# The low halves of ten weight pieces, moved on VectorE from the middle of a step to its end

## Chip, cores and metric

One Trainium2 chip, all 8 cores. Each core works on its own 8 of the 64 batch items, and no core talks to another. The metric is device microseconds of the slowest core. Engines are called PE (TensorE), DVE (VectorE), ACT (ScalarE), POOL (GpSimd) and SP (SyncE, which only issues DMAs here).

## The reference, cut to what matters

Two attention layers over `x` (64, 128, 384) with an additive bias `adj` (64, 128, 128), the second with a feed-forward block:

```
x = layernorm(x + L0(x, adj))      # 12 heads of 32
x = layernorm(x + L1(x, adj))      # 8 heads of 48, then a feed-forward block
L0: q, k, v = x@Wq.T, x@Wk.T, x@Wv.T + bv;  a = softmax(q@k.T * 384**-0.5 + adj);  (a@v)@Wo.T + bo
L1: q, k, v with biases; a = softmax(q@k.T * 48**-0.5 + adj); x = rms(x + (a@v)@wo + bo)
    x = rms(x + silu(x@w1 + b1)@w2 + b2)       # 384 -> 1536 -> 384
```

## The kernel before, in words

**Split operands.** PE multiplies fp32r operands. For precision every operand is split into a high half (fp32r) and a low half (what is left), and each product is made of three matmuls: high by high, high by low, low by high. For a weight piece ACT writes the high half (`high_w`, L647, `act.activation(... Copy)` from the fp32 buffer `stage`), and DVE the low half (`low_w`, L817, one `scalar_tensor_tensor` of 128x1152 that reads `stage` and the high half, both in SBUF, and writes SBUF). `stage` has two areas; a new piece may be loaded by SP only once the low half of the piece that lay there before is taken (`STAGED_BEFORE`, L353), and PE may use a piece once `w_low` counts it.

**Steps.** The attention of the 8 items in layer 0 and again in layer 1 makes 16 steps, n = 0 to 15, and four phases of four items. In step n the engines work on neighbouring items, each engine in a fixed order written by hand:

- PE: X transposes (L431, only at the start of a phase: steps 5 and 9), scores of item n+1 (L483), projections due in the middle, output projection of item n-1 (L526), more projections (K and Q: L446, V: L443), transposes of the probabilities of item n (L496), more projections, attention times V of item n (L510, L516).
- DVE: low halves of X (L846), `add_adjacency(n+1)` (L864: twelve or eight 128x128 pieces, the bias added and the row maximum taken), `residual(n-1)` (L898) and `moments(n-1)` (L902, L904), evacuations of projections (V: L835 or L837 and L839; K and Q: L846 or L848), **`low_w` of one piece**, more evacuations, `largest(n+1)` (L873, layer 0 only), `weigh(n+1)` (L881, L885: reciprocals of the row sums), more evacuations, `low_o(n)` (L890: the low half of the attention output).
- ACT: exponentials of item n+1 (L675) in two batches, copies of the transposed probabilities `pT` (L687), high halves of projections (L659, L661), `high_o(n)` (L694), and then `high_w` of a piece.
- POOL: `finish(n-1)` (the layer norm's end, L1095 to L1101 in layer 0; L1106 to L1115 in layer 1), `normalise(n+1)` (L1084: the probabilities times 1/sum, in three or two pieces of 128x512), `add_bo(n+1)` (L1077).

So an item goes PE scores, DVE bias, ACT exponentials, DVE `weigh`, POOL `normalise`, PE transposes, ACT copies, PE attention, ACT `high_o`, DVE `low_o`, PE output, DVE `residual` and `moments`, POOL `finish`. `finish` of items 3, 7 and 11 lets PE transpose the new x for the next phase.

Ten pieces go through the code that is changed. `SPLIT_AT` gives the step after which ACT takes the high half; DVE takes the low half one step later: K1 in step 3, Q1 in 4, V1 in 5, O1 in 6, w10 in 8, w11 in 10, w12 in 11, w13 in 12, w20 in 14, w23 in 15. PE first needs them at steps 5, 6, 7, 9, 13 (w10), 14 (w11), and in the feed-forward block (the rest).

Of the kernel before, what the change touches and what calls it, by code (L numbers as in the profile page):

```python
# [101 lines left out]
def build(nc, x, x_turned, adj_in, q0, k0, v0, bv0, o0, bo0, q1, bq1, k1, bk1, v1, bv1, o1, bo1,  # L102
# [13 lines left out]
    with ExitStack() as ctx:  # L116
# [193 lines left out]
        def last_use(kind, ph):  # L310
# [10 lines left out]
        SPLIT_AT = {2: ["K1"], 3: ["Q1"], 4: ["V1"], 5: ["O1"], 7: ["w10"], 9: ["w11"], 10: ["w12"],  # L321
                    11: ["w13"], 13: ["w20"], 14: ["w23"]}
# [20 lines left out]
        def _(sp):  # L343
            def load_w(name):
                staged, src, _, _ = pieces[name]
                if name in STAGED_BEFORE:

                    before = STAGED_BEFORE[name]
                    if before in W2_LATE:
                        sp.wait_ge(w2_low, W2_LATE.index(before) + 1)  # L350
                    else:
                        sp.wait_ge(w_low, W_NO[before])
                sp.dma_start(staged, src).then_inc(w_loaded[name], 16)  # L353
# [286 lines left out]
        def _(act):  # L640
            def high_w(name):

                staged, _, dst, scale = pieces[name]
                act.wait_ge(w_loaded[name], 16)
                if name in FREED:
                    act.wait_ge(*FREED[name])
                act.activation(dst[:, HIGH], staged, ACT.Copy, scale=scale).then_inc(w_high, 1)  # L647
# [162 lines left out]
        def _(dve):  # L810
            dve.memset(minus_half[:, :], -0.5).then_inc(half_made, 1)

            def low_w(name):

                staged, _, dst, scale = pieces[name]
                dve.wait_ge(w_high, W_NO[name])
                dve.scalar_tensor_tensor(out=dst[:, LOW], in0=staged, scalar=scale, in1=dst[:, HIGH].bitcast(F32),  # L817
                                         op0=ALU.mult, op1=ALU.subtract).then_inc(w_low, 1)
# [6 lines left out]
            def evacuate(kind, ph, i):  # L825
                u = USE_NO[(kind, ph, i)]
                src = j_bank[:, u % JB, :]
                L = layers[ph // GROUPS]
                if kind == "V":
                    dve.wait_ge(j_ready, u + 1)  # L830
                    if ph == GROUPS:

                        dve.memset(v_tail[i][:, :, 16:48], 0.0).then_inc(v_padded, 1)
                    if L is layer0:
                        op = dve.tensor_tensor(v[:, i, 0:D], src[:, 0:D], L.bv[:, :], ALU.add)  # L835
                    else:
                        dve.tensor_tensor(v[:, i, 0:2 * P], src[:, 0:2 * P], L.bv[:, 0:2 * P], ALU.add)  # L837
                        for a in range(2):
                            op = dve.tensor_tensor(v_tail[i][:, :, a * 48:a * 48 + 16],  # L839
                                                   src[:, 2 * P:D].rearrange("p (j a d) -> p j a d", a=2, d=16)[:, :, a, :],  # L840
                                                   L.bv[:, 2 * P:D].rearrange("p (j a d) -> p j a d", a=2, d=16)[:, :, a, :], ALU.add)
                else:
                    dve.wait_ge(high_done, HIGH_NO[(kind, ph, i)] + 1)
                    hi = rows_of(kind, ph, HIGH, i).bitcast(F32)
                    if kind == "X" or L is layer0:
                        op = dve.tensor_tensor(rows_of(kind, ph, LOW, i), src, hi, ALU.subtract)  # L846
                    else:
                        op = dve.scalar_tensor_tensor(out=rows_of(kind, ph, LOW, i), in0=src, in1=hi, op0=ALU.add, op1=ALU.subtract,  # L848
                                                      scalar=(bqs_c if kind == "Q" else bk_c)[:, i:i + 1])
                op.then_inc(j_done, 1)  # L850

            def add_adjacency(n):
                L = of(n)
                if n < N and n % G == 0:
                    dve.wait_ge(adj_loaded[n // G], 16)
                at_least(dve, abs_done, min(n, N))
                for e in range(L.heads):
                    j, c = divmod(e, L.nb)
                    h = c * HB + j
                    if c == 0:  # L860

                        at_least(dve, exp_done, SB * (n - 1) + j + 1 if n > 0 else 0)
                        dve.wait_ge(s_ready, SB * n + j + 1)
                    op = dve.tensor_tensor_reduce(out=scores[:, h, :], in0=s_bank[:, j, c * P:(c + 1) * P],  # L864
                                                  in1=adj[:, n % N, :], scale=-1.0, scalar=HIGHEST, op0=ALU.add,
                                                  op1=ALU.min, accum_out=neg_max[:, n % 2, h:h + 1])
                    if c == L.nb - 1:
                        op.then_inc(s_read, 1)

            def largest(n):  # L870

                dve.wait_ge(s_read, SB * (n + 1))
                dve.tensor_reduce(row_abs[:, n % 2, :], scores[:, :, :], AX.X, ALU.max,  # L873
                                  apply_absolute_value=True).then_inc(abs_done, 1)

            def weigh(n):

                L = of(n)
                dve.wait_ge(exp_done, SB * (n + 1))
                dst = inv_sum if L is layer0 else weight  # L880
                dve.reciprocal(dst[:, n % 2, 0:L.heads], row_sum[:, n % 2, 0:L.heads]).then_inc(inv_ready if L is layer0 else weight_ready, 1)  # L881
                if L is layer0:
                    dve.wait_ge(inv_ready, n + 1)
                    dve.wait_ge(abs_done, n + 1)
                    dve.scalar_tensor_tensor(out=weight[:, n % 2, :], in0=row_abs[:, n % 2, :], scalar=0.0,  # L885
                                             in1=inv_sum[:, n % 2, :], op0=ALU.is_gt, op1=ALU.mult).then_inc(weight_ready, 1)

            def low_o(n):
                dve.wait_ge(o_high_done, n + 1)
                dve.tensor_tensor(oT[:, LOW, :, :].rearrange("p c k -> p (c k)"), o_bank[:, 0:D],  # L890
                                  oT[:, HIGH, :, :].rearrange("p c k -> p (c k)").bitcast(F32), ALU.subtract).then_inc(o_low_done, 1)

            def residual(n):
                dve.wait_ge(op_ready, n + 1)
                dve.wait_ge(xb_ready, n + 1)

                at_least(dve, fin_ready, n - 1)
                dve.tensor_tensor(y[:, n % 2, :], o_bank[:, 0:D], xb[:, n % 2, :], ALU.add).then_inc(y_ready, 1)  # L898

            def moments(n):  # L900
                dve.wait_ge(y_ready, n + 1)
                dve.bn_stats(stats[:, n % 2, :], y[:, n % 2, :]).then_inc(stats_ready, 1)  # L902
                dve.wait_ge(stats_ready, n + 1)
                dve.bn_aggr(mean_var[:, n % 2, :], stats[:, n % 2, :]).then_inc(mean_var_ready, 1)  # L904

            def low_h(t, c):
                dve.wait_ge(hT_high, t * DC + c + 1)
                dve.tensor_tensor(xT[:, LOW, c, :], turn_bank[t][c], xT[:, HIGH, c, :].bitcast(F32),
                                  ALU.subtract).then_inc(hT_low, 1)
# [68 lines left out]
            for n in range(STEPS):  # L978
                more = n + 1 < STEPS
                if n == G:  # L980

                    dve.wait_ge(vectors_loaded[1], 16 * 7)
                    dve.wait_ge(bias_scaled, 1)
                for use in EARLY[n]:
                    evacuate(*use)
                if more:
                    add_adjacency(n + 1)
                if n == 0:
                    low_w("O0")
                if n > 0:  # L990
                    residual(n - 1)
                if n > 0:
                    moments(n - 1)
                for use in MIDDLE[n]:
                    evacuate(*use)
                for name in SPLIT_AT.get(n - 1, []):
                    low_w(name)
                if n == TURN_STEP:
                    for c in range(DC):
                        low_h(0, c)  # L1000
                for use in BEFORE[n]:
                    evacuate(*use)
                if more and n + 1 < N:
                    largest(n + 1)
                if more:
                    weigh(n + 1)
                for use in AFTER[n]:
                    evacuate(*use)
                low_o(n)


            dve.wait_ge(s_ready, SB * STEPS)
# [201 lines left out]
```

## Time and profile before

| | |
|---|---|
| median of 2 timed runs | 297.06 us (288.69 and 305.44) |
| the profiled execution's own time | 288.73 us |
| its span, slowest core (core 2) | 286.7 us (all cores 283.4 to 286.7) |
| granted TensorE clock, by core | 0.982 to 0.996 |
| PE busy | 268.5 us (94%) |
| DVE, ACT, POOL busy | 193.0, 164.8, 150.9 us (67%, 57%, 53%) |
| DMA | 20.62 MB, mean 72 GB/s |

A time is read from the start of the span of core 2. An engine's busy time is a sum over stages; what a wait costs is read where it stands. The timeline gives one line per run of like instructions: start, duration, engine, line, operation, output from inputs, count, and in square brackets how long the engine had been idle before it, and what released it.

### The profile page before, as it was taken

How to read it: one execution, taken by the hardware profiler on the slowest of the kernel's cores; microseconds unless marked ns; L12 is line 12 of the kernel's file. 1: busy time of each engine (PE TensorE's matmuls, PEld its weight loads, DVE VectorE, ACT ScalarE, POOL GpSimd, SP SyncE). 2: the span in 40 equal slices, each digit the busy share in tenths (PEclk: the TensorE clock that was granted, in tenths of full speed). 3: DMA queues.
4: the chain of work that ended last, by engine and by line, in shares of the span. 5: the costliest groups of instructions: out<-in, count | busy, mean ns of one | idle time of the engine just before them, and what ended most of it. 6: DMA issues, size and time to landing. Idle time of an engine off the chain costs nothing.

```text
span 286.7 us, 6442 instructions; the slowest of 8 cores (283.4 to 286.7 us)
## 1 busy us (share of the span) xinstructions
PE 268.5 (94%) x2254; PEld 234.3 (82%) x2254; DVE 193.0 (67%) x624; ACT 164.8 (57%) x490; POOL 150.9 (53%) x195
## 2 busy tenths in 40 slices
PE   7798799997999999999999899999999999999990
PEld 6578689885888888988888688888999987899990
DVE  2745988879998877765776845329755648424764
ACT  3632988789978688748487677469500247640000
POOL 1000256738756948747769996737971156001431
PEclk9999799999999999999999999999999999999998
DMA  6799580002333032300012202041302010100001
GB/s 180 193 156 310 107 227 22 14 2 52 89 112 112 1 139 58 112 0 3 21 64 86 82 2 85 5 135 27 139 2 83 27 57 1 55 0 3 27 30 55
DMA packets 16960, 20.62 MB, mean 72 GB/s; under 512 B 3360, under 2 KB 16160, under 8 KB 16928
## 3 DMA queue, kind: packets, MB, share of 16 engines
q1 hardware_dynamic: 16928, 20.20, 24.8%
q8 instruction: 19, 0.31, 0.4%
q14 instruction: 13, 0.11, 0.1%
HBM read 17.05 MB, written 3.15 MB: 70 GB/s over the span
## 4 chain that ended last, share of the span: by engine, by line
PE 63%; POOL 6%; DVE 3%; issue 2%; ACT 1%; POOLq 0%; DVEq 0%; ACTq 0%
PE bank L580 17%; PE bank L560 17%; PE bank L446 9%; PE bank L526 5%; PE bank L483 3%; PE bank L443 3%; PE bank L496 3%; PE bank L510 2%; POOL probs L1084 1%; PE bank L431 1%; DVE scores L864 1%; POOL x_nat L1106 1%; PE bank L537 1%; PE bank L516 1%; POOL scalars L1107 1%
## 5 line engine op out<-in xcount | busy, mean ns | idle before, releaser
L675 ACT ACTIVATE probs<-scores,neg_max 128x128 f32<-128x128 f32 x160 | 62.2, 395 | 14.6 <-DVE neg_max L864 13.6
L1084 POOL TENSOR_TENSOR probs<-probs,weight 128x512 f32<-128x512 f32 x40 | 40.6, 1041 | 50.7 <-DVE weight L885 48.4
L560 PE MATMUL bank<-xT,w_slot 128*128 128x512 f32 x216 | 51.3, 393 | 0.1
L560 PEld LDWEIGHTS bank<-xT,w_slot 128*128 128x128 f32 x216 | 40.0, 188 | 9.1 <-issue 1.1
L864 DVE CUSTOM_DVE_ANT_0 scores<-bank,adj 128x128 f32<-128x128 f32 x160 | 35.2, 287 | 3.5 <-PE bank L483 3.0
L446 PE MATMUL bank<-xT,w_slot 128*128 128x512 f32 x135 | 32.9, 395 | 1.0 <-DVE gT L846 1.0
L675 ACT ACTIVATION_READ_ACCUMULATOR probs<-scores,neg_max 128x1 f32 x160 | 30.9, 193 | 0.0
L446 PEld LDWEIGHTS bank<-xT,w_slot 128*128 128x128 f32 x135 | 24.9, 188 | 6.5 <-issue 1.4
L918 DVE TENSOR_TENSOR gT<-bank,gT 128x512 fp32r<-128x512 f32 x24 | 16.0, 686 | 15.9 <-ACT gT L726 15.7
L687 ACT ACTIVATE pT<-bank 128x512 f32<-128x512 f32 x40 | 21.3, 594 | 5.5 <-PE bank L496 5.4
L1132 POOL TENSOR_TENSOR z_scalars<-z_scalars,minus_half 128x1 f32<-128x1 f32 x8 | 6.4, 802 | 33.7 <-DVE z_scalars L936 33.7
L443 PE MATMUL bank<-w_slot,xT 128*128 128x384 f32 x108 | 21.6, 345 | 1.1 <-DVE v L835 0.8
L496 PE MATMUL bank<-ident,probs 128*128 128x128 f32 x160 | 20.6, 273 | 1.4 <-POOL probs L1084 1.4
L496 PEld LDWEIGHTS bank<-ident,probs 128*128 128x128 f32 x160 | 18.3, 141 | 3.4 <-issue 1.1
L483 PE MATMUL bank<-gT 32*128 32x128 f32 (+1 forms) x576 | 20.2, 279 | 0.7 <-DVE neg_max L864 0.7
L483 PEld LDWEIGHTS bank<-gT 32*128 32x128 f32 x576 | 17.4, 186 | 4.1 <-issue 4.1
L817 DVE SCALAR_TENSOR_TENSOR w_slot<-stage,w_slot 128x1152 fp32r<-128x1152 f32 (+1 forms) x16 | 17.7, 1114 | 4.2 <-ACT w_slot L647 4.2
L721 ACT ACTIVATE bank<-bank,b_c 128x512 f32<-128x512 f32 x19 | 12.5, 659 | 13.4 <-PE bank L560 13.4
L580 PE MATMUL bank<-w_slot,gT 128*128 128x384 f32 x108 | 20.2, 335 | 0.0
L443 PEld LDWEIGHTS bank<-w_slot,xT 128*128 128x128 f32 x108 | 18.4, 188 | 2.2 <-DVE w_o L822 1.1
L580 PEld LDWEIGHTS bank<-w_slot,gT 128*128 128x128 f32 x108 | 18.9, 188 | 0.2
L580 PE MATMUL bank<-w_o,gT 128*128 128x384 f32 x96 | 17.9, 334 | 0.0
(112 smaller groups left out, 524.4 us busy)
## 6 DMA issues: line engine op xcount, KB each, us to landing
stage<-in_L_gnn_w_dram SPq DMA_DIRECT2D x8, 576.0 KB, 4.1
x_nat<-in_x_dram SPq DMA_DIRECT2D x2, 768.0 KB, 14.5
x<-x_nat SPq DMA_DIRECT2D x8, 192.0 KB, 3.0
v<-x SPq DMA_DIRECT2D x8, 192.0 KB, 2.5
out_dram<-xb SPq DMA_DIRECT2D x8, 192.0 KB, 1.9
probs<-in_x_turned_dram SPq DMA_DIRECT2D x3, 256.0 KB, 5.0
pT<-in_x_turned_dram SPq DMA_DIRECT2D x1, 768.0 KB, 12.5
stage<-in_L_gnn_Wk_dram SPq DMA_DIRECT2D x3, 192.0 KB, 5.1
```

Of the source, the lines that this page charges most:

```text
L443: mm = pe.matmul(dst[:, 0:D], x_T[ph][:, a, c, i * P:(i + 1) * P], w[:, b, c, :], start=k == 0, stop=k == len(todo) - 1)
L446: mm = pe.matmul(dst, w[:, a, c, i * P:(i + 1) * P], x_T[ph][:, b, c, :], start=k == 0, stop=k == len(todo) - 1)
L483: mm = pe.matmul(out_, query_rows(a, c)[rows, keys], moving, start=c == 0 and part == 0, stop=c == DC - 1 and part == 2, skip_group_check= ...
L496: mm = pe.transpose(s_bank[:, q, j * P:(j + 1) * P], probs[:, n % 2, q * HB + j, :], ident[:, :])
L560: mm = pe.matmul(f_banks[F_AT[k]], w[:, a, c, (m % PIECE) * P:(m % PIECE + 1) * P], xT[:, b, c, :], start=i == 0, stop=i == len(todo) - 1)
L580: mm = pe.matmul(s_bank[:, n % 3, 0:D], gT[:, m, a, g * P:(g + 1) * P], place[:, b, at, :], start=m == order[0] and i == 0, stop=m == orde ...
L675: op = act.activation(probs[:, n % 2, h, :], scores[:, h, :], ACT.Exp, scale=-1.0, bias=neg_max[:, n % 2, h:h + 1], accum_out=row_sum[:, n ...
L687: act.activation(pT[:, q * HB:(q + 1) * HB, :].rearrange("p h k -> p (h k)"), s_bank[:, q, :], ACT.Copy).then_inc(pT_ready, 1)
L817: dve.scalar_tensor_tensor(out=dst[:, LOW], in0=staged, scalar=scale, in1=dst[:, HIGH].bitcast(F32), op0=ALU.mult, op1=ALU.subtract).then_ ...
L864: op = dve.tensor_tensor_reduce(out=scores[:, h, :], in0=s_bank[:, j, c * P:(c + 1) * P], in1=adj[:, n % N, :], scale=-1.0, scalar=HIGHEST ...
L918: dve.tensor_tensor(gT[:, m, LOW, :], gate_bank(t, m), gT[:, m, HIGH, :].bitcast(F32), ALU.subtract).then_inc(g_low, 1)
L1084: pool.tensor_tensor(probs[:, n % 2, hs, :], probs[:, n % 2, hs, :], weight[:, n % 2, hs].unsqueeze(2).to_broadcast([P, HB, P]), ALU.mult) ...
```

## The change

The loop that calls `low_w` for the piece of the step before is moved, within step n of DVE, from behind the middle evacuations to behind `low_o(n)`, the last instruction of the step. Nothing is added or removed; PE, ACT, POOL and SP issue the same instructions in the same order.

```diff
                 for use in MIDDLE[n]:
                     evacuate(*use)
-                for name in SPLIT_AT.get(n - 1, []):
-                    low_w(name)
                 if n == TURN_STEP:
                     for c in range(DC):
                         low_h(0, c)
...
                 for use in AFTER[n]:
                     evacuate(*use)
                 low_o(n)
+                for name in SPLIT_AT.get(n - 1, []):
+                    low_w(name)
```

First place, DVE, end of step 4 and start of step 5 of the kernel before (L898 to L904 are residual and moments of item 3, L817 the low half of the piece Q1, L835 V evacuations, L873 `largest(5)`, L881 and L885 `weigh(5)`, L890 `low_o(4)`, L846 the low halves of the new X):

```order
L898 TENSOR_TENSOR y<-bank,xb 128x384
L902 BN_STATS stats<-y 128x6
L904 BN_AGGR mean_var<-stats 128x2
L817 SCALAR_TENSOR_TENSOR w_slot<-stage,w_slot 128x1152
L835 TENSOR_TENSOR v<-bank,bv_b 128x384
L873 TENSOR_REDUCE row_abs<-scores 128x12
L881 RECIPROCAL inv_sum<-row_sum 128x12
L885 SCALAR_TENSOR_TENSOR weight<-row_abs,inv_sum 128x12
L835 TENSOR_TENSOR v<-bank,bv_b 128x384
L890 TENSOR_TENSOR oT<-bank,oT 128x384
L846 TENSOR_TENSOR xT<-bank,xT 128x512 x3
```

The same place on DVE in the changed kernel:

```order
L904 BN_AGGR mean_var<-stats 128x2
L835 TENSOR_TENSOR v<-bank,bv_b 128x384
L873 TENSOR_REDUCE row_abs<-scores 128x12
L881 RECIPROCAL inv_sum<-row_sum 128x12
L885 SCALAR_TENSOR_TENSOR weight<-row_abs,inv_sum 128x12
L835 TENSOR_TENSOR v<-bank,bv_b 128x384
L890 TENSOR_TENSOR oT<-bank,oT 128x384
L817 SCALAR_TENSOR_TENSOR w_slot<-stage,w_slot 128x1152
L846 TENSOR_TENSOR xT<-bank,xT 128x512 x3
L864 ISA scores,neg_max<-bank,adj 128x128
```

The weight instruction has moved from behind the moments to between `low_o(4)` and the X evacuations, and so ahead of `add_adjacency(6)`.

Second place, DVE, step 10 and the start of step 11 of the kernel before (L848 are the evacuations of Q of phase 3, L817 is the piece w11, L881 `weigh(11)`, L837 and L839 a V evacuation, L890 `low_o(10)`, the last row the first instruction of `add_adjacency(12)`):

```order
L904 BN_AGGR mean_var<-stats 128x2
L848 SCALAR_TENSOR_TENSOR gT<-bank,bqs_c,gT 128x512
L817 SCALAR_TENSOR_TENSOR w_slot<-stage,w_slot 128x1152
L848 SCALAR_TENSOR_TENSOR gT<-bank,bqs_c,gT 128x512 x2
L881 RECIPROCAL weight<-row_sum 128x8
L837 TENSOR_TENSOR v<-bank,bv_b 128x256
L839 TENSOR_TENSOR v<-bank,bv_b 128x4x16 x2
L890 TENSOR_TENSOR oT<-bank,oT 128x384
L864 ISA scores,neg_max<-bank,adj 128x128
```

The same place on DVE in the changed kernel:

```order
L904 BN_AGGR mean_var<-stats 128x2
L848 SCALAR_TENSOR_TENSOR gT<-bank,bqs_c,gT 128x512 x3
L881 RECIPROCAL weight<-row_sum 128x8
L837 TENSOR_TENSOR v<-bank,bv_b 128x256
L839 TENSOR_TENSOR v<-bank,bv_b 128x4x16 x2
L890 TENSOR_TENSOR oT<-bank,oT 128x384
L817 SCALAR_TENSOR_TENSOR w_slot<-stage,w_slot 128x1152
L864 ISA scores,neg_max<-bank,adj 128x128
```

Here too it now stands between `low_o` and `add_adjacency`, with nothing between it and the latter.

## Rows read from the trace of the kernel before

**Rows 1.** The page: busy time, share of the span and instructions of each engine.
```profile
PE 268.5 (94%) x2254; PEld 234.3 (82%) x2254; DVE 193.0 (67%) x624; ACT 164.8 (57%) x490; POOL 150.9 (53%) x195
```
**Rows 2.** Timeline of PE, the transposes of item 13: start us, us, line, operation [idle before <-releaser].
```profile
163.76 0.63 PE L496 MATMUL bank<-ident,probs 128*128 128x128 f32 x4 [0.79 <-POOL probs L1084]
```
**Rows 3.** Timeline of DVE: the weight instruction L817 at four places.
```profile
36.49 1.57 DVE L817 SCALAR_TENSOR_TENSOR w_slot<-stage,w_slot 128x1152 fp32r<-128x1152 f32 x1
...
75.20 1.32 DVE L817 SCALAR_TENSOR_TENSOR w_slot<-stage,w_slot 128x1152 fp32r<-128x1152 f32 x1
...
149.32 1.33 DVE L817 SCALAR_TENSOR_TENSOR w_slot<-stage,w_slot 128x1152 fp32r<-128x1152 f32 x1
...
157.91 1.82 DVE L817 SCALAR_TENSOR_TENSOR w_slot<-stage,w_slot 128x1152 fp32r<-128x1152 f32 x1
```
**Rows 4.** Timeline of POOL beside those four, and one L1107 with none beside it.
```profile
36.80 2.13 POOL L1077 TENSOR_TENSOR xb<-x_nat,bo_b 128x384 f32<-128x384 f32 x1
...
75.38 1.23 POOL L1095 TENSOR_SCALAR scalars<-mean_var 128x1 f32<-128x1 f32 x1 [0.79 <-DVE mean_var L904]
...
149.49 2.04 POOL L1106 TENSOR_TENSOR x_nat<-y,alpha_b 128x384 f32<-128x384 f32 x1 [1.89 <-DVE mean_var L904]
...
157.50 1.01 POOL L1106 TENSOR_TENSOR x_nat<-y,alpha_b 128x384 f32<-128x384 f32 x1
158.48 1.31 POOL L1107 TENSOR_TENSOR scalars<-mean_var 128x1 f32<-128x1 f32 x1
...
166.49 0.19 POOL L1107 TENSOR_TENSOR scalars<-mean_var 128x1 f32<-128x1 f32 x1
```
**Rows 5.** Timeline of POOL: `normalise` of items 4, 5 and 7.
```profile
70.58 3.04 POOL L1084 TENSOR_TENSOR probs<-probs,weight 128x512 f32<-128x512 f32 x3 [0.53 <-DVE weight L885]
...
79.08 3.04 POOL L1084 TENSOR_TENSOR probs<-probs,weight 128x512 f32<-128x512 f32 x3 [0.69 <-DVE weight L885]
...
104.88 3.04 POOL L1084 TENSOR_TENSOR probs<-probs,weight 128x512 f32<-128x512 f32 x3 [3.52 <-DVE weight L885]
```
**Rows 6.** Timeline of DVE and ACT around the ends of steps 3 and 4.
```profile
69.62 0.48 ACT L694 ACTIVATE oT<-bank 128x384 fp32r<-128x384 f32 x1
...
70.42 0.55 DVE L890 TENSOR_TENSOR oT<-bank,oT 128x384 fp32r<-128x384 f32 x1
71.38 0.29 DVE L864 CUSTOM_DVE_ANT_0 scores<-bank,adj 128x128 f32<-128x128 f32 x1 [0.41 <-ACT bqs_c L761]
...
79.38 0.55 DVE L890 TENSOR_TENSOR oT<-bank,oT 128x384 fp32r<-128x384 f32 x1
80.31 1.89 DVE L846 TENSOR_TENSOR xT<-bank,xT 128x512 fp32r<-128x512 f32 x3 [0.38 <-ACT xT L659]
```
**Rows 7.** Timeline of PE: X transposes and first K projection of phase 2, transposes, output projection.
```profile
78.44 1.80 PE L431 MATMUL bank<-ident,x_nat 128*128 128x128 f32 x12 [0.28 <-POOL x_nat L1101]
...
83.02 4.29 PE L446 MATMUL bank<-xT,w_slot 128*128 128x512 f32 x18
...
107.68 1.47 PE L496 MATMUL bank<-ident,probs 128*128 128x128 f32 x12
...
112.83 1.80 PE L526 MATMUL bank<-w_slot,oT 128*128 128x384 f32 x9
```
**Rows 8.** Timeline of DVE, steps 7 and 9, and PE's first K projection of phase 3.
```profile
112.12 0.56 DVE L890 TENSOR_TENSOR oT<-bank,oT 128x384 fp32r<-128x384 f32 x1 [0.19 <-ACT oT L694]
...
120.92 1.89 DVE L846 TENSOR_TENSOR xT<-bank,xT 128x512 fp32r<-128x512 f32 x3
...
123.96 4.29 PE L446 MATMUL bank<-xT,w_slot 128*128 128x512 f32 x18
```
**Rows 9.** Timeline of POOL and DVE, end of step 10 and start of step 11.
```profile
144.58 2.04 POOL L1084 TENSOR_TENSOR probs<-probs,weight 128x512 f32<-128x512 f32 x2 [0.68 <-DVE weight L881]
...
145.49 0.56 DVE L890 TENSOR_TENSOR oT<-bank,oT 128x384 fp32r<-128x384 f32 x1 [0.44 <-ACT oT L694]
146.29 0.29 DVE L864 CUSTOM_DVE_ANT_0 scores<-bank,adj 128x128 f32<-128x128 f32 x1 [0.25 <-PE bank L483]
```

## The prediction

> **What bounds the kernel now.** I read the page first: PE is busy for 94% of the span and DVE for 67% [rows 1]. PE runs nearly without a gap, so the change can only matter where PE waits, or where it is made to wait; what DVE's total is does not matter, and the change leaves it alone. I then read the timeline of PE for its waits (in the square brackets), and DVE, ACT and POOL beside them. From step 3 on, where the first moved instruction stands, PE's waits are few. The reader is to see three kinds of place: a new phase, where PE waits for x from POOL and soon after for DVE's low halves of X [rows 7]; the output projection right behind `low_o` [rows 7, 8]; and steps 11 to 13, where POOL works back to back from 149.49 [rows 4] and PE waits for it [rows 2].
>
> **What the moved instruction costs where it was.** Alone, L817 takes 1.32 to 1.33 us. Issued while POOL runs an instruction it takes 1.57 or 1.82 [rows 3]. The other side is clearer: POOL's L1107 takes 0.19 us by itself and 1.31 next to the L817 of 157.91; L1095 1.23 next to the one of 75.20; L1106 2.04 next to the one of 149.32, against 1.01 otherwise; `add_bo` 2.13 next to the one of 36.49 [rows 3, 4]. So the two exclude each other. At 157.91 the L817 is issued while L1106 runs to 158.51 (157.50 + 1.01); it ends at 157.91 + 1.82 = 159.73, 1.22 us after POOL's instruction; POOL's next starts, by its own 0.19, at about 159.6, which is 1.1 later. In short: L817 waits for the POOL instruction under way, passes the next one, and puts it off by 1.1 us. In the middle of the step it fell on `finish`, where it cost POOL 1.0 to 1.1 us.
>
> **What it costs where it goes.** Behind `low_o(n)` it stands right in front of `add_adjacency(n+2)` (or of the X evacuations), and `low_o(n)` follows `weigh(n+1)` by a fraction of a us, which releases `normalise(n+1)`. `normalise` is three instructions in a row in layer 0 (3.04 us), two in layer 1 (2.04). `low_o(4)` runs from 79.38 and `normalise(5)` from 79.08; at the end of step 3 the pair is 70.42 and 70.58, at the end of step 10 145.49 and 144.58 [rows 5, 6, 9]. So the moved instruction always meets `normalise`. That it waits for one piece of it is shown by the L817 of 36.49: issued during the last of the pieces before the `add_bo` of 36.80, it took 0.24 longer than alone and put `add_bo` off by 1.1 [rows 3, 4]. The Trainium skill ("SBUF — State Buffer", Who interferes with whom) has the rule for it: a VectorE instruction with two SBUF inputs and a GpSimd instruction that reads SBUF share a read interface, and whichever starts first holds it to its end. L817 reads `stage` and the high half there, `normalise` the probabilities. The rule speaks against this change: with it the sum is the one below, without it the first rival's.
>
> **The sum, place by place.**
>
> *End of step 3 to step 5.* With L817 gone from the middle of step 3, `low_o(3)` can start when ACT's high half is there, at 69.62 + 0.48 = 70.10, not at 70.42: a gain of 0.3. It ends near 70.68, `normalise(4)` has begun at about 70.3 and its first piece (3.04 / 3 = 1.0) ends at 71.3; L817 waits 0.6, takes 1.2, and `add_adjacency(5)` starts near 72.45 where it was 71.38 [rows 5, 6]: 1.07 late. Behind it all of step 4 is late: ACT's exponentials, `residual(3)` and `finish(3)`. `finish(3)` gets back the 1.0 us that its L1095 lost [rows 4], so PE's X transposes start about 0.07 late [rows 7]. `low_o(4)` is some 0.9 late (DVE was the one that it waited for, with little idle time ahead), ends at 80.8, and L817 meets the first piece of `normalise(5)`, which is just as late (79.97 to 81.0). X is evacuated from 82.2 on, not from 80.31: 1.85 late. It took until 82.20 and PE began the K projection at 83.02 [rows 6, 7], so 0.8 of it is hidden: **+1.05** on PE. The evacuations of K after that are released by PE's matmuls again, and ACT and DVE fall back to 1.05 late.
>
> *Steps 5 and 6.* L817 of V1 delays `add_adjacency(7)`, but between it and the next thing that PE wants of DVE lie PE's own K and Q projections: nothing. L817 of O1 meets `normalise(7)` (104.88) and puts its second and third piece off by 1.1. PE's transposes start at 107.68 and take 0.45 a bank, so the third is at 108.55, 0.65 after the third piece is ready (107.92) [rows 5, 7]: **+0.4**. `add_adjacency(8)` is 1.85 late, ACT's exponentials and copies with it. ACT has idle time there that hides a part; between the 0.2 that an L817 without the lock would leave and the full 1.85 I take 0.75 for `low_o(7)`. `low_o(7)` ended at 112.68 and PE's output projection began at 112.83, right behind [rows 7, 8]: **+0.75**.
>
> *Step 8 to 9.* L817 of w10 meets the second piece of `normalise(9)` and delays the X evacuations by 1.5. They ended at 122.81 and PE began K at 123.96 [rows 8]: 1.15 hidden, and with the 0.1 between the engines **+0.25**.
>
> *Steps 10 to 13.* `low_o(10)` ends at 146.05, while the second piece of `normalise(11)` runs to 146.62 [rows 9]; L817 of w11 ends near 147.8, and `add_adjacency(12)` is 1.5 late (146.29). With it `residual(10)` and `finish(10)` (149.49). That one gets its 1.03 us back (2.04 less 1.01), but L817 of w12 now meets it or `normalise(12)`: +1.1. `finish(11)` gets 1.1 back (1.31 less 0.19) and L817 of w13 takes 1.1 from POOL in front of `normalise(13)`. 1.5 - 1.03 + 1.1 = 1.57; about 0.1 of it goes into POOL's gaps. POOL had no idle time between 149.49 and the transposes of item 13, for which PE waited 0.79 us [rows 2]: **+1.45**.
>
> *Step 14 and after.* L817 of w20 meets `normalise(15)`, and L817 of w23 has only the feed-forward block behind it. The loads that SP issues behind the low halves start later too, but ACT takes the high halves of the loaded pieces a step or more after that: nothing. The closest is w13, loaded behind the low half of w11 at the end of step 10 and wanted at the end of step 11.
>
> Sum: 1.05 + 0.4 + 0.75 + 0.25 + 1.45 = 3.9 us. Against the profiled execution's own 288.73 (span 286.7) that is **292.6 us**, 1.35% more. The runs shown are 288.69 and 305.44 with a median of 297.06; the profile stands at the lower one, and I forecast on that basis.
>
> **Rivals.**
>
> *The lock with `normalise` is not felt.* If L817 ran its 1.3 us at once and POOL went on, `add_adjacency` would be 0.5 late in step 4 and 0.9 to 1.3 elsewhere: +0.45 at the K projection of step 5, +0.2 at `low_o(7)`, and in steps 11 to 13 POOL would gain (0.9 - 1.03 - 1.1) and PE would lose its wait of 0.79 [rows 2]: in all 0.1 less, 288.6 us, no change. The 2.13 of `add_bo` [rows 4] speaks against it.
>
> *Faster: POOL's chain decides.* `finish(2)` to `finish(11)` each lose a wait of 1.0 to 1.1. If the late `add_adjacency` is covered everywhere (DVE has 33% idle), PE gains what it waited: 0.3 at `low_o(3)`, 0.3 at the X transposes [rows 7], 0.8 to 1.3 in steps 12 and 13: 1.7 less, 287.0 us. It decides if `add_adjacency(12)` is under 0.9 us late; it is 1.5 by my rows.
>
> *Slower by more.* L817 loses to POOL's next piece as well and waits for one more, 1.0 us, at each place. Then the X evacuations of step 5 are 1.0 to 2.0 later again, all of it on PE; those of step 9 and `low_o(7)` 0.5 to 1.0, POOL's chain 1.0: 3.5 to 5 us more, 296 to 297.5 us. At 157.91 L817 went in between two POOL instructions that follow each other without a gap [rows 3, 4], which speaks against it.
>
> **How the numbers follow.** My forecast (290.3 to 294.5) 0.58; the unfelt lock, or a sum of which half is absorbed (288 to 290.3), 0.18; the faster one 0.06; the slower one, or my sum with more delay at each new phase (over 294.5), 0.18. The range of 288.3 to 297.0 leaves out most of the faster case and the end of the slowest. A measurement of this kernel can tell about 2% from no change, 5.8 us: over 294.5 is slower, 0.21 with the edge of my own case; under 282.9 is faster, which no case gives, 0.02; the rest 0.77.
>
> **What would show it.** In the profile after: L817 at 1.7 to 2.3 us instead of 1.33 in most places; L1106 and L1107 at 1.01 and 0.19 and L1095 1.0 shorter; one piece of `normalise` at about 2.1 us in most items of layer 0 and 1; PE's L446 idle about 1 us at the start of phase 2 with DVE's xT as its releaser; L526 in step 8 waiting for oT; PE waiting for L1084 by 2 us or more in items 12 and 13. It would be wrong if L817 stayed at 1.33 (no lock), if PE's waits for xT did not appear (the slack at the new phases was larger than the 0.8 I read), or if `finish(10)` did not start later against PE.

## The result and the profile after

The changed kernel took 293.14 us (median of 11 runs, 291.43 to 304.97), the kernel before 297.15 us (median of 10 runs, 288.69 to 315.7). In some executions of every kernel one die's granted clock was lower and the time longer; the ratios here and below leave those executions out, and where only one other is left, no ratio is given. The ratio is **1.0123, 95% interval 1.0094 to 1.0152**: slower by 1.2%, or 3.6 us on 289. The profiled execution took 291.55 us beside 288.73 before.

The page of the changed kernel, beside [rows 1]:

```profile
PE 270.0 (93%) x2254; PEld 233.5 (81%) x2254; DVE 195.8 (68%) x624; ACT 164.6 (57%) x490; POOL 150.7 (52%) x195
```

DVE and PE are busy a little longer with the same instructions. POOL's sum is the same: what `finish` gained, `normalise` and `add_bo` lost. The timeline of DVE (slowest core, 3), the moved L817 and what stands around it:

```profile
69.54 1.92 DVE L817 SCALAR_TENSOR_TENSOR w_slot<-stage,w_slot 128x1152 fp32r<-128x1152 f32 x1
71.39 0.28 DVE L864 CUSTOM_DVE_ANT_0 scores<-bank,adj 128x128 f32<-128x128 f32 x1
...
78.41 0.23 DVE L881 RECIPROCAL inv_sum<-row_sum 128x12 f32<-128x12 f32 x1 [1.03 <-ACT probs L675]
78.67 0.17 DVE L885 SCALAR_TENSOR_TENSOR weight<-row_abs,inv_sum 128x12 f32<-128x12 f32 x1
78.76 0.55 DVE L835 TENSOR_TENSOR v<-bank,bv_b 128x384 f32<-128x384 f32 x1
79.23 0.55 DVE L890 TENSOR_TENSOR oT<-bank,oT 128x384 fp32r<-128x384 f32 x1
79.69 1.49 DVE L817 SCALAR_TENSOR_TENSOR w_slot<-stage,w_slot 128x1152 fp32r<-128x1152 f32 x1
81.10 1.87 DVE L846 TENSOR_TENSOR xT<-bank,xT 128x512 fp32r<-128x512 f32 x3
...
105.32 1.92 DVE L817 SCALAR_TENSOR_TENSOR w_o<-stage,w_o 128x1152 fp32r<-128x1152 f32 x1
```

And POOL on the same core: `normalise(7)`, the `add_bo` of steps 8 and 10, `finish(10)` with its last instruction, `normalise(13)`:

```profile
104.98 4.15 POOL L1084 TENSOR_TENSOR probs<-probs,weight 128x512 f32<-128x512 f32 x3 [3.41 <-DVE weight L885]
...
122.28 2.13 POOL L1077 TENSOR_TENSOR xb<-x_nat,bo_b 128x384 f32<-128x384 f32 x1
...
148.14 2.12 POOL L1077 TENSOR_TENSOR xb<-x_nat,bo_b 128x384 f32<-128x384 f32 x1
...
152.45 1.01 POOL L1106 TENSOR_TENSOR x_nat<-y,alpha_b 128x384 f32<-128x384 f32 x1 [2.18 <-DVE mean_var L904]
...
155.42 1.99 POOL L1115 TENSOR_TENSOR x_nat<-x_nat,gamma_b 128x384 f32<-128x384 f32 x1
...
164.27 3.15 POOL L1084 TENSOR_TENSOR probs<-probs,weight 128x512 f32<-128x512 f32 x2
```

L817 takes 1.92 instead of 1.33 at two of the places shown and 1.49 at the third; over the moved pieces of this size it takes 1.35 to 2.06. `normalise(7)` takes 4.15 instead of 3.04 [rows 5]; L1106 is back at 1.01 from 2.04 [rows 4]. In layer 0 the delay falls on `normalise`; in layer 1 it falls mostly on the POOL instruction behind it (`add_bo` 2.13 and 2.12, L1115 1.99), and on `normalise(13)` (3.15 instead of 2.04). PE's timeline on that core shows where it arrived:

```profile
69.77 1.80 PE L526 MATMUL bank<-w_slot,oT 128*128 128x384 f32 x9 [1.02 <-DVE oT L890]
...
77.43 1.09 PE L431 MATMUL bank<-ident,x_nat 128*128 128x128 f32 x8
79.46 0.63 PE L431 MATMUL bank<-ident,x_nat 128*128 128x128 f32 x4 [0.94 <-DVE v L835]
...
83.03 4.36 PE L446 MATMUL bank<-xT,w_slot 128*128 128x512 f32 x18
...
107.77 1.14 PE L496 MATMUL bank<-ident,probs 128*128 128x128 f32 x8
109.28 0.63 PE L496 MATMUL bank<-ident,probs 128*128 128x128 f32 x4 [0.37 <-POOL probs L1084]
109.66 1.81 PE L443 MATMUL bank<-w_slot,xT 128*128 128x384 f32 x9
...
113.86 1.82 PE L526 MATMUL bank<-w_slot,oT 128*128 128x384 f32 x9 [0.37 <-DVE oT L890]
...
125.38 4.42 PE L446 MATMUL bank<-xT,w_slot 128*128 128x512 f32 x18 [0.20 <-DVE xT L846]
...
149.87 1.09 PE L496 MATMUL bank<-ident,probs 128*128 128x128 f32 x8 [0.32 <-DVE neg_max L864]
...
158.55 0.63 PE L496 MATMUL bank<-ident,probs 128*128 128x128 f32 x4 [0.23 <-POOL probs L1084]
159.55 0.63 PE L496 MATMUL bank<-ident,probs 128*128 128x128 f32 x4 [0.37 <-POOL probs L1084]
...
166.57 0.63 PE L496 MATMUL bank<-ident,probs 128*128 128x128 f32 x4 [0.72 <-POOL probs L1084]
167.57 0.63 PE L496 MATMUL bank<-ident,probs 128*128 128x128 f32 x4 [0.37 <-POOL probs L1084]
```

To set kernels beside each other I use distances between starts on PE, free of what lies ahead of step 4. **O3** is the output projection of item 3 (71.11 before, 69.77 after), **K2** and **K3** the first K projections of phases 2 and 3, **O7** and **O10** the output projections of items 7 and 10, **T** the first transpose of x1 (L537), **F** the first feed-forward matmul (L560). From F to the end of the span every core of both kernels takes 119.0 to 119.2 us, so the whole change lies ahead of it. Each row of the tables is of one core on which the nine matmuls of O3 take their usual 1.79 to 1.84 us (on other cores they take up to 3.22, see the last section), all in us:

| kernel | O3 to K2 | K2 to O7 | O7 to K3 | K3 to O10 | O10 to T | O3 to F |
|---|---|---|---|---|---|---|
| before | 11.91 | 29.81 | 11.13 | 22.23 | 19.03 | 96.53 |
| changed | 13.26 | 30.83 | 11.52 | 22.37 | 20.28 | 100.68 |
| difference | +1.35 | +1.02 | +0.39 | +0.14 | +1.25 | +4.15 |

O3 itself comes about 0.26 earlier: PE waits 1.02 for `low_o(3)` in the row above where in the kernel before it is this, with 1.28:

```profile
71.11 1.80 PE L526 MATMUL bank<-w_slot,oT 128*128 128x384 f32 x9 [1.28 <-DVE oT L890]
```

4.15 - 0.26 (1.28 - 1.02) = 3.9 us is the whole price on such a core. Over all eight cores O3 to F takes 97.19 us on average before and 100.62 in the changed kernel, 3.43 more, or 3.2 with the earlier start taken off; the timed 3.6 lies between 3.2 and 3.9.

### The profile page after: what moved, and what is told of

Read it like the earlier page. It is cut to its first block, busy times and chain, and to the rows that moved or that the text cites. A ratio compares the mean times of both kernels' runs of the same rounds, so it can differ in the third digit from the quotient of the medians.

```text
span 289.6 us, 6442 instructions; the slowest of 8 cores (286.2 to 289.6 us)
## 1 busy us (share of the span) xinstructions
PE 270.0 (93%) x2254; PEld 233.5 (81%) x2254; DVE 195.8 (68%) x624; ACT 164.6 (57%) x490; POOL 150.7 (52%) x195
## 3 DMA queue, kind: packets, MB, share of 16 engines
HBM read 17.05 MB, written 3.15 MB: 70 GB/s over the span
## 4 chain that ended last, share of the span: by engine, by line
PE 57%; ACT 5%; issue 5%; POOL 4%; DVE 4%; POOLq 0%; DVEq 0%; ACTq 0%
PE bank L580 17%; PE bank L560 17%; PE bank L446 9%; PE bank L526 4%; ACT probs L675 3%; PE bank L496 2%; POOL probs L1084 2%; PE bank L483 2%; PE bank L443 2%; PE bank L510 1%; ACT pT L687 1%; PE bank L516 1%; PE bank L537 1%; POOL x_nat L1106 1%; DVE scores L864 1%
## 5 line engine op out<-in xcount | busy, mean ns | idle before, releaser
L1084 POOL TENSOR_TENSOR probs<-probs,weight 128x512 f32<-128x512 f32 x40 | 46.2, 1180 | 53.2 <-DVE weight L885 49.3
L560 PE MATMUL bank<-xT,w_slot 128*128 128x512 f32 x216 | 51.3, 393 | 0.1
L560 PEld LDWEIGHTS bank<-xT,w_slot 128*128 128x128 f32 x216 | 40.0, 188 | 9.1 <-issue 1.1
L446 PE MATMUL bank<-xT,w_slot 128*128 128x512 f32 x135 | 33.1, 396 | 1.3 <-DVE gT L846 1.1
L446 PEld LDWEIGHTS bank<-xT,w_slot 128*128 128x128 f32 x135 | 24.8, 188 | 7.4 <-issue 1.4
L496 PE MATMUL bank<-ident,probs 128*128 128x128 f32 x160 | 21.3, 274 | 3.3 <-POOL probs L1084 2.6
L817 DVE SCALAR_TENSOR_TENSOR w_slot<-stage,w_slot 128x1152 fp32r<-128x1152 f32 (+1 forms) x16 | 20.1, 1264 | 3.9 <-ACT w_slot L647 3.8
L1077 POOL TENSOR_TENSOR xb<-x_nat,bo_b 128x384 f32<-128x384 f32 x16 | 20.6, 1290 | 0.0
```

The costliest lines, as they stand in the source:

```text
L446: mm = pe.matmul(dst, w[:, a, c, i * P:(i + 1) * P], x_T[ph][:, b, c, :], start=k == 0, stop=k == len(todo) - 1)
L496: mm = pe.transpose(s_bank[:, q, j * P:(j + 1) * P], probs[:, n % 2, q * HB + j, :], ident[:, :])
L560: mm = pe.matmul(f_banks[F_AT[k]], w[:, a, c, (m % PIECE) * P:(m % PIECE + 1) * P], xT[:, b, c, :], start=i == 0, stop=i == len(todo) - 1)
L1077: pool.tensor_tensor(xb[:, n % 2, :], x_nat[:, n % N, :], L.bo[:, :], ALU.add).then_inc(xb_ready, 1)
L1084: pool.tensor_tensor(probs[:, n % 2, hs, :], probs[:, n % 2, hs, :], weight[:, n % 2, hs].unsqueeze(2).to_broadcast([P, HB, P]), ALU.mult) ...
```

## The experiments

All are timed against the kernel before on the same chip; in the edits only DVE's list changes, save in `spread` and `spread_v`, where loads and high halves move along.

### One piece, two pieces, three pieces moved

`k1_only`, `q1_only`, `v1o1` and `w11to13` are the kernel before with `low_w` moved for the named pieces alone:

```diff
                 for name in SPLIT_AT.get(n - 1, []):
-                    low_w(name)
+                    if name not in ['K1']:
+                        low_w(name)
...
                 low_o(n)
+                for name in SPLIT_AT.get(n - 1, []):
+                    if name in ['K1']:
+                        low_w(name)
```

> Only the L817 of K1 goes to the end of its step (step 3), the other nine stay in the middle. Theory of the prediction, corrected by the trace after: this one instruction makes add_adjacency(5) about 1.1 us late, the exponentials and weigh(5) with it, and PE waits in its third X transpose for the bank that the V evacuation behind weigh(5) empties. PE's distance from the output projection of item 3 to the first K projection of phase 2 goes from 11.91 us to 13.0 to 13.3; the run is 0.9 to 1.2 us slower (0.3 to 0.4%). Rival, as the prediction had it: the wait comes from X's own evacuation behind the L817 of Q1; then this run pays only the late finish(3), and the distance is 12.5 to 12.9. Rival without a lock: add_adjacency(5) is 0.5 late, distance under 12.5.

> Only the L817 of Q1 goes to the end of its step (step 4), right in front of the X evacuations. As the prediction had it: the X evacuations are 1.3 us late, 0.8 of it hidden, the distance from the output projection of item 3 to the first K projection grows by 0.2 to 0.5 us (11.91 to 12.1 to 12.4). Corrected theory: weigh(5) and the V evacuation are not late, finish(3) is 1.0 shorter, X evacuations end just before PE wants them: distance 11.6 to 12.1, time within 0.3 us of before, 0.1% at most.

> Only the L817 of V1 and O1 go to the ends of steps 5 and 6. Theory: V1 costs nothing, O1 meets normalise(7); PE waits for the third piece of probabilities of item 7 (about 0.4 us) and for low_o(7) (0.35 to 0.75 us more): 0.8 to 1.2 us slower (0.3 to 0.4%). POOL's L1084 of item 7 takes 4.15 us for its three pieces instead of 3.04. Rival without a lock: L1084 stays at 3.04 and the time within 0.3 us.

> Only the L817 of w11, w12 and w13 go to the ends of steps 10, 11 and 12. Theory: finish(10) starts 1.5 us late, gets 1.0 back, and the two L817 behind take 1.1 each from POOL where the middle ones had taken 1.0 and 1.1: 1.2 to 1.6 us slower (0.4 to 0.55%), PE's waits for L1084 in items 12 and 13 about the same as before (1.3 us) with new waits ahead of them. Rival, POOL's chain is relieved: finish(10) and finish(11) are shorter by 2.1 in all, PE loses its waits and the run is 0.5 to 1.3 us faster.

| kernel | ratio to before (95%) | O3 to K2 | K2 to O7 | O7 to K3 | K3 to O10 | O10 to T | O3 to F |
|---|---|---|---|---|---|---|---|
| k1_only | none | 13.21 | 29.82 | 11.16 | 22.23 | 19.05 | 97.88 |
| q1_only | 1.0017 (0.9993 to 1.0041) | 12.01 | 29.91 | 11.15 | 22.23 | 19.06 | 96.77 |
| v1o1 | 1.0040 (1.0001 to 1.0078) | 11.88 | 30.74 | 11.16 | 22.23 | 19.06 | 97.48 |
| w11to13 | 1.0019 (0.9965 to 1.0074) | 11.90 | 29.85 | 11.13 | 22.24 | 20.27 | 97.81 |

The parts add up. K1 alone makes O3 to K2 what it is in the changed kernel, 1.30 longer; Q1 alone makes it 0.1 longer; V1 and O1 cost 0.93, all between K2 and O7; w11 to w13 cost 1.24 between O10 and T. 1.30 + 0.93 + 1.24 = 3.5 of 4.15. Of the rest, 0.39 + 0.14 lie between O7 and O10, where w10's is the only moved L817; w10 was not moved alone, so this is what is left for it and not shown. Q1 alone costs 0.1 twice, up to K2 and behind it, which is the corrected forecast (11.6 to 12.1) and not that of the prediction (12.1 to 12.4). `w11to13` is slower by its distances, not faster as the rival had it. The times of the single runs are too wide to show the parts (the intervals of `q1_only` and `w11to13` hold no change); the distances, the same to 0.1 on every core without the longer O3, do.

In `k1_only` PE's wait was not where I had expected it. Timeline of PE, core 1 (POOL's lines are numbered 4 higher, L1105 is the L1101 of the kernel before):

```profile
67.18 1.83 PE L526 MATMUL bank<-w_slot,oT 128*128 128x384 f32 x9 [1.02 <-DVE oT L890]
...
75.83 1.80 PE L431 MATMUL bank<-ident,x_nat 128*128 128x128 f32 x12 [1.12 <-POOL x_nat L1105]
```

With Q1's L817 still in the middle, `finish(3)` loses its 1.0 as before and is late by `add_adjacency(5)` as well, so PE waits for it and finds the bank free. The distance was right, the releaser was not.

### Is it DVE's time or the two inputs?

The kernel before, with one more instruction behind `low_o`, in eight steps (`spare_max` is a new 128x1 tile; nobody reads what either instruction writes):

```diff
                 low_o(n)
+                if n in (3, 4, 5, 6, 8, 10, 11, 12):
+                    dve.tensor_reduce(spare_max[:, 0:1], adj[:, 0:8, :], AX.XY, ALU.max)
```

or, in its place, the same number of elements with two inputs:

```diff
+                    dve.scalar_tensor_tensor(out=w2_extra[:, :, :, :].rearrange("p a c n -> p (a c n)")[:, 0:8 * P],
+                                             in0=adj[:, 0:8, :].rearrange("p h k -> p (h k)"), scalar=1.0,
+                                             in1=adj[:, 0:8, :].rearrange("p h k -> p (h k)"),
+                                             op0=ALU.mult, op1=ALU.subtract)
```

> The kernel before, with one more DVE instruction behind low_o in steps 3 to 6, 8 and 10 to 12: a maximum over 128x1024 of adj, one SBUF input, about 1.2 us, whose result nobody reads. It takes the DVE time of a moved L817 but should not exclude POOL. Lock theory: L1084 keeps its 3.04 and 2.04 us, add_adjacency is 0.7 to 1.2 us late, PE pays 0.7 at the X transposes of phase 2, 0.1 to 0.4 in steps 7 to 9, 0.9 in POOL's chain: 1.5 to 2.3 us slower. Rival, only DVE's occupation counts and not the inputs: the same time as the run with two inputs.

> The kernel before, with one more DVE instruction at the same eight places: a scalar_tensor_tensor of 128x1024 with both inputs in SBUF, result unused. Lock theory: it waits for a piece of normalise and puts the next POOL instruction off by about 1 us; L1084 goes to 4.0 us in items 4 to 7; PE pays 1.2 to 1.4 at the X transposes, about 1.2 in step 7, 0.3 in step 9 and, since the middle L817 stay too, three times 1.0 to 1.5 in POOL's chain of steps 11 to 13: 5 to 7 us slower, 3 to 5 us more than the run with one input. Rival without a lock: within 0.5 us of the other.

| kernel | ratio to before (95%) | O3 to K2 | K2 to O7 | O7 to K3 | K3 to O10 | O10 to T | O3 to F |
|---|---|---|---|---|---|---|---|
| dummy_reduce | 1.0068 (1.0042 to 1.0094) | 12.52 | 30.02 | 11.14 | 22.20 | 19.69 | 97.99 |
| dummy_two | 1.0191 (1.0152 to 1.0230) | 13.17 | 30.69 | 11.35 | 22.33 | 21.77 | 101.73 |

Groups by line, the DVE instruction and `normalise`, first of the run with one input (`normalise` is L1087 there), then of the run with two (L1089):

```profile
L1012 DVE TENSOR_REDUCE spare_max<-adj 128x1 f32<-128x1024 f32 x8 | 9.7, 1209 | 0.0
```

```profile
L1087 POOL TENSOR_TENSOR probs<-probs,weight 128x512 f32<-128x512 f32 x40 | 40.6, 1042 | 48.9 <-DVE weight L886 47.2 <-DVE weight L882 1.6
```

```profile
L1011 DVE SCALAR_TENSOR_TENSOR w_extra<-adj 128x1024 fp32r<-128x1024 f32 x8 | 13.0, 1627 | 0.0
```

```profile
L1089 POOL TENSOR_TENSOR probs<-probs,weight 128x512 f32<-128x512 f32 x40 | 44.6, 1140 | 47.1 <-DVE weight L885 45.3 <-DVE weight L881 1.8
```

With one input, POOL's `normalise` keeps its 40.6 us; with two it takes 4.0 more. The price is 0.7% against 1.9%, 1.46 against 5.20 us from O3 to F. So of the price of the added instructions DVE's time alone makes a quarter to a third, and the rest comes from the exclusion between DVE and POOL. (The split is that of this pair; the ten L817 stand in the middle here as well, so POOL's chain of steps 11 to 13 is delayed twice.) The pair differs in one thing more: the one-input instruction writes 128x1, the other 128x1024. That the inputs count and not the writing is shown by the kernel before: three L846, each with one input in SBUF, one in PSUM (`bank`) and 128x512 written to SBUF, run from 80.31 to 82.20 beside `normalise(5)`, which keeps its 3.04 [rows 5, 6]. That settles the first rival: the lock is felt. The Trainium skill ("SBUF — State Buffer", Who interferes with whom) says that a DVE instruction with two SBUF inputs contends with a GpSimd instruction that reads SBUF, and that `tensor_reduce` does not contend. Both runs agree with it (44.6 and 40.6 us).

### Other places for the ten

In `before_weigh` all ten stand in front of `weigh(n+1)`; in `spread` six stand there, and w12, w13, w20 and w23 go to steps 13, 14, 15 and behind the last, with the loads that hang on them:

```diff
+        LOW_AT = {3: ["K1"], 4: ["Q1"], 5: ["V1"], 6: ["O1"], 8: ["w10"], 10: ["w11"]}
+        LOW_MIDDLE = {13: ["w12"], 14: ["w13"], 15: ["w20"]}
...
-                for name in SPLIT_AT.get(n - 1, []):
+                for name in LOW_MIDDLE.get(n, []):
                     low_w(name)
...
+                for name in LOW_AT.get(n, []):
+                    low_w(name)
                 if more:
                     weigh(n + 1)
```

> All ten L817 directly in front of weigh(n+1), behind the evacuations and the row maximum, where DVE waits for ACT in most steps. Theory: they miss finish in steps 3 to 10 (L1095 0.23, X transposes of phase 2 start 0.3 earlier) and never meet normalise; in steps 11 and 12 nothing stands between the old and the new place, so POOL's chain stays as it was: 0.1 to 0.4 us faster than before. Rival, what matters is how late in the step they stand: slower by 0.5 us or more.

> K1, Q1, V1, O1, w10 and w11 in front of weigh as in the other run; w12 goes to the middle of step 13, w13 of step 14, w20 of step 15 and w23 behind the last step, with the loads and high halves that hang on them moved along (w20's and w23's high halves one step later). POOL's chain of steps 11 to 13 is then free of L817. Theory: finish(10) and finish(11) take 1.0 and 1.1 us less, PE loses its waits for L1084 in items 12 and 13 (1.35 us in all) and 0.3 at the X transposes: 1.2 to 1.7 us faster than before, 0.4 to 0.6%. Rival, the chain waits for something else next (ACT's exponentials): under 0.5 us.

| kernel | ratio to before (95%) | O3 to K2 | K2 to O7 | O7 to K3 | K3 to O10 | O10 to T | O3 to F |
|---|---|---|---|---|---|---|---|
| before_weigh | 1.0013 (0.9994 to 1.0032) | 11.92 | 29.93 | 11.13 | 22.23 | 19.03 | 96.66 |
| spread | 0.9983 (0.9958 to 1.0007) | 11.88 | 29.93 | 11.14 | 22.23 | 17.91 | 95.50 |

`before_weigh` is no change. The gain that I expected at the X transposes was made and lost again, on PE of core 3 (O3 at 67.37):

```profile
74.34 1.09 PE L431 MATMUL bank<-ident,x_nat 128*128 128x128 f32 x8
75.88 0.63 PE L431 MATMUL bank<-ident,x_nat 128*128 128x128 f32 x4 [0.45 <-DVE v L835]
```

They start 6.97 behind O3, not 7.33, but the third waits for a bank of the projections that DVE's V evacuation behind `weigh(5)` empties. `spread` takes L817 out of POOL's chain and gains 1.12 between O10 and T. From O3 to F it gains 1.03, less than the 1.2 to 1.7 that I expected, since the 0.3 at the X transposes is lost again here too; its interval still reaches 1.0007.

### Which wait ends last at the start of phase 2

Three edits of the changed kernel in step 4: the V evacuations in front of `weigh(5)` (`v_first`), Q1's L817 there (`q1_weigh`), and both. The edit of both is shown, against the changed kernel; `G` is 4:

```diff
+                if n == G:
+                    low_w("Q1")
+                if n == G:
+                    for use in AFTER[n]:
+                        evacuate(*use)
                 if more:
                     weigh(n + 1)
-                for use in AFTER[n]:
-                    evacuate(*use)
+                if n != G:
+                    for use in AFTER[n]:
+                        evacuate(*use)
                 low_o(n)
                 for name in SPLIT_AT.get(n - 1, []):
-                    low_w(name)
+                    if name != "Q1":
+                        low_w(name)
```

> The changed kernel, with one edit: in step 4 the V evacuation of DVE goes from behind weigh(5) to in front of it, so that PE's third X transpose gets its bank a us earlier. Theory, two waits end at the same moment: X's evacuation behind the L817 of Q1 then ends last, and PE's distance from the output projection of item 3 to the first K projection stays at 13.1 to 13.3 us (13.24 in the changed kernel, 11.90 before), PE waiting for DVE's xT for 0.8 to 1.0 us. Rival, the bank alone was the cause: 12.2 to 12.5.

> The changed kernel, with one edit: the L817 of Q1 stands in front of weigh(5), where DVE waits for ACT, and no longer in front of the X evacuations. Two waits at once: the third X transpose still waits for its bank, distance 13.0 to 13.3 us. Rival, as the prediction had it (X's evacuation alone): 12.1 to 12.5.

> The changed kernel with both of these edits. Two waits at once: both gone, distance 12.2 to 12.5 us, the span 0.8 to 1.0 us under that of the changed kernel. Rival, add_adjacency(5) reaches PE by a third way (ACT's copies, finish(3)): 12.8 or more.

| kernel | ratio to before (95%) | O3 to K2 | O3 to F |
|---|---|---|---|
| v_first | 1.0087 (1.0050 to 1.0124) | 13.24 | 100.62 |
| q1_weigh | 1.0106 (1.0051 to 1.0160) | 13.21 | 100.54 |
| v_and_q1 | no ratio | 12.88 | 100.10 |

PE's timeline of `v_first` (core 3, O3 at 70.49), of `q1_weigh` (core 2, 69.83) and of both (core 3, 67.94):

```profile
78.15 1.53 PE L431 MATMUL bank<-ident,x_nat 128*128 128x128 f32 x12
...
83.73 4.38 PE L446 MATMUL bank<-xT,w_slot 128*128 128x512 f32 x18 [1.13 <-DVE xT L846]
```

```profile
79.65 0.63 PE L431 MATMUL bank<-ident,x_nat 128*128 128x128 f32 x4 [1.08 <-DVE v L835]
```

```profile
77.43 0.63 PE L431 MATMUL bank<-ident,x_nat 128*128 128x128 f32 x4 [0.74 <-DVE v L835]
```

Taking one wait away brings the other out, full size, and the distance does not move. With both it is only 0.36 shorter, not the 0.8 to 1.0 that I expected: in my edit Q1's L817 stands in front of the V evacuation and puts it off itself. The rival on record for this run (12.8 or more, over a third way) holds in part: in `v_first` and in the changed kernel the X transposes begin 7.66 behind O3 (78.15 - 70.49, 77.43 - 69.77), where it was 7.33 before (78.44 - 71.11), because `finish(3)` is late. In the run with both edits it is 7.66 again, so this 0.33 stays. So two waits of equal length stood beside each other; that both could be had away is not shown. (`v_first` and `q1_weigh` are timed by two executions each; the distances carry the argument.)

Last, `spread` with the V evacuation in front of `weigh(5)`:

> The run with w12, w13, w20 and w23 spread over later steps, with the V evacuation of step 4 in front of weigh(5) too. There the X transposes began 0.35 us earlier than before and PE lost it again waiting 0.40 us for the bank. Theory: the distance from the output projection of item 3 to the first K projection goes from 11.90 to 11.5 to 11.7 us, and the run is 1.2 to 1.5 us faster than before (0.4 to 0.5%). Rival: X's high and low halves end last, the distance stays 11.9 and the time that of the run without this edit.

It took 0.9956 of the time before (95% interval 0.9930 to 0.9981), **1.3 us faster**; O3 to K2 is 11.55 and O3 to F 95.18. This version beats both kernels. PE on core 4 no longer waits at the third transpose (its lines are numbered 2 higher):

```profile
73.90 1.82 PE L433 MATMUL bank<-ident,x_nat 128*128 128x128 f32 x12
```

## Where the prediction was wrong, and what in it held

**What can be told from no change.** This step failed. The prediction put at 2% (5.8 us) what a measurement of this kernel can tell from no change, with no row behind that figure, and so gave 0.77 to a time that is not told from it, although its own sum said 3.9 us slower. The runs showed an interval of 0.3% to either side of 1.2%: the kernel is slower, beyond the noise. The figure of 292.6 us is also to be read against the 288.7 that it was worked out from; against the median of 297.06 that stood beside it, it reads as faster, which the sum does not say.

**The path in step 5.** This step failed too: "X is evacuated from 82.2 on ... **+1.05** on PE", with L446 waiting about 1 us for DVE's xT. PE did not wait for xT there. It waited for something that I had not looked for, the bank of the third X transpose, which the V evacuation behind the late `weigh(5)` empties (0.94). The X evacuation was indeed about as late (81.10 - 69.77 = 11.33 behind O3, where it was 80.31 - 71.11 = 9.20), and hidden behind that wait; `v_first` brings it out with 1.13. So the missing wait does not mean that the slack was larger than the 0.8 read, as the prediction's own sign would have it. That both waits are of one length is luck, and so the size came out (1.35 from O3, less the 0.26 of the earlier start, is 1.09). One moved instruction, K1's in step 3, gives 1.30 by itself (there over the late `finish(3)`), while I had put the last part on Q1's.

**The terms.** The total agrees: 3.9 us predicted, 3.9 by the distances, 3.6 timed. Of the terms some were too large and some too small, and that they cancel is luck as well:

| term | predicted | measured |
|---|---|---|
| start of phase 2 | +1.05 | +1.09 |
| steps 5 and 6, up to the transposes of item 7 | 0 | +0.08 |
| step 7, third piece of `normalise(7)` | +0.4 | +0.66 |
| step 7, `low_o(7)` | +0.75 | +0.28 |
| steps 8 and 9, up to K3 | +0.25 | +0.39 |
| K3 to O10 | 0 | +0.14 |
| steps 10 to 13 | +1.45 | +1.25 |

**Step 7.** The most mis-sized term is the 0.75 for `low_o(7)`, a choice between 0.2 and 1.85. Both parts are read from starts on PE: the transposes of item 7 began at 107.68 [rows 7] and the projection behind them here:

```profile
108.91 1.83 PE L443 MATMUL bank<-w_slot,xT 128*128 128x384 f32 x9
```

That is 1.23 us; in the changed kernel it is 109.66 - 107.77 = 1.89, so 0.66 more. From there to O7 it is 3.92 before (112.83 - 108.91) and 4.20 after (113.86 - 109.66): 0.28 more.

**Steps 10 to 13.** PE's waits for L1084 in items 12 and 13 sum to 1.69 us (1.35 before), not the 2 or more that I named; a further 0.32 stands in item 11, where PE waits for `add_adjacency(12)`.

**The lock and what it costs.** Right, and shown by the pair of added instructions. In most places L817 waits for one POOL instruction (1.92 for 1.33) and puts the next off by 1.1 (4.15 for 3.04).

**The rivals.** The unfelt lock fell by `dummy_two`. The relief of POOL's chain exists: `spread` shows 1.12 us of it, but only where L817 doesn't come back to POOL and DVE in the next step (`before_weigh`, where it does, has none). The slower one did not occur; L817 never waited for a second piece.

## What to carry to other kernels

An instruction moved out of the middle of an engine's step to "where the step is over" stands in front of the next step's first work; ask what it delays there, and with whom it shares a port at that moment. In these traces a DVE instruction with two SBUF inputs and a POOL instruction run one behind the other, each waiting for the one under way (1.1 us a time): put it where POOL is idle, or where neither is waited for. Where PE waits at one place for two things that are late together, removing either wait alone shows nothing.

## What the runs showed that was not expected

The distances fall into groups. In the kernel before, O3 to K2 is 11.9 us on four cores, 12.7 to 13.0 on three and 14.2 on one; in the changed kernel it is 13.2 to 13.3 on all eight. PE waits 1.28 us for `low_o(3)` at that place, and on some cores its clock is then granted at 0.5, the lower of its two levels (1.2 instead of 2.4 GHz), as in this stretch on core 1 of the kernel before (us, busy of PE, PEld, DVE, ACT, POOL, granted clock, DMA share, GB/s) and the matmuls in it:

```profile
67.00:69.00 2.00, 1.60 (x5) 1.63 (x6) 1.59 (x14) 1.06 (x5) 2.00 (x3) 0.50 0.87 312
69.00:71.00 2.00, 2.00 (x8) 2.00 (x7) 1.63 (x15) 2.00 (x11) 1.87 (x2) 0.50 0.01 5
```

```profile
67.40 3.22 PE L526 MATMUL bank<-w_slot,oT 128*128 128x384 f32 x9 [1.29 <-DVE oT L890]
```

3.22 us for nine matmuls that take 1.80. In the changed kernel O3 takes 2.68 to 3.22 us on six of the eight cores and the distance is the same on all: the loss goes into the wait that PE has right behind it anyway. Over the eight cores the mean distance is 12.54 before and 13.24 after, so the change costs 0.7 there on average and 1.35 only where the clock was full. Why it falls on some cores and not on others was not tried.
